# Reordering the first item and the last attention items of an eight-core decoder kernel

## Chip, cores and metric

The kernel runs on the eight cores of one Trainium2 chip, each on its own share of the work, with no exchange between them. The metric is the device time of the slowest core, in microseconds (us).

## What is computed

The input x is 4 sequences of 512 rows by 512. Layer normalisation, then a two-layer decoder whose attention is retention with a decay, then an expert layer quantised to int8, then a gated MLP with a routed part:

```python
x = x + attn_ref(layernorm(x), ...)          # two layers of the following
    xn  = layer_norm(x, g, b)
    ret = msr(xn, Wq[i], Wk[i], Wv[i], Wg[i], Wo[i], ...) + x
    rn  = layer_norm(ret, g, b)
    x   = gelu(rn @ W1[i] + b1[i]) @ W2[i] + b2[i] + ret
x = x + smooth_quant_expert(layernorm(x), ...)
x = x + gated_mlp(layernorm(x), ...)

def msr(...):                                # 8 heads of 64
    scores = einsum('bnhd,bmhd->bhnm', q, k) * D      # D: causal, powers of gamma
    y = group_norm(einsum('bhnm,bmhd->bnhd', scores, v))
    return silu(x @ Wg) * y @ Wo
```

## The kernel before

Every core computes the decoder for one sequence; a batch row lies on two cores, each of which gives half of its tokens at the end. A float32 product is made as three products of parts: every operand is split into a rounded high part and a low part (operand minus high). Weights come by DMA in chunks into two buffers of raw values (`raw_in`, `raw_out`), and are split into `w_in` and `w_out`. Each chunk of input weights has two halves of 1024 columns: in attention the first holds q and k, the rest v and g. The first half's split belongs to POOL (`split_in_high`, `split_in_low`), the rest's high part to ACT (`split_in`) and its low part to DVE, or in the last attention item to POOL (`split_in_rest`). Chunk two of the very first stage is special: ACT rounds its first half itself.

A layer has eight attention items and then eight FFN items (`ITEMS`): pairs of a chunk (two heads, or 512 hidden columns) and a half of the sequence h (256 tokens), in the order (0,0) (1,0) (0,1) (1,1) (2,0) (3,0) (2,1) (3,1). Item n counts over both layers. An item on PE: rows of k and v (`kv_rows`), q (`role`), the values of the item before (`values`), the turn of k (`key_turn`), sums for the group norm of the item before (`sum_turn`), scores, the gate, and state sums (`key_state`). ACT makes high parts and copies (`k_hi`, `y_copy`, `diag_hi`), DVE low parts, masks (`mask_scores`), group norm (`y_sum`, `y_scale`) and layer norm (`ln_stats`, `ln_rows`), POOL powers (`y_pow`, `norm_pow`) and low parts (`diag_low`, v_low, kr_low). Masked scores lie in bank 2 for the first head, in `masked` for the second.

The layer norm of a half goes: statistics and rows on DVE, eight transposes on PE (`ln_turn`), scale and shift into `x_affine` on ACT (`ln_affine`), copy and subtraction into `x_turned` on DVE (`ln_split`, two pairs of tiles). For the first half of the FFN stage this lies in attention item 7, for the second half in FFN item 1; FFN items 0 and 2 are the first to read them. The second half of the kernel's input is normalised in attention item 0 (`input_stats`, `input_var`, `input_rows`), which also shifts the residual in place (`input_resid`).

Each engine runs its instructions in the order of its program, written out by hand; semaphores are counters on which another engine waits. All low parts are one line of a helper (L1135), all three-part products L210, L211 and L212.

## Time and profile before

| | us |
|---|---|
| median of 3 runs | 521.88 (519.18 to 522.76) |
| the profiled execution | 520.16 |
| its span, slowest core (5) | 518.4 |
| spans of cores 0 to 7 | 517.0, 517.6, 517.9, 517.9, 518.1, 518.4, 515.8, 517.7 |
| mean granted clock of cores 0 to 7 | 1.0, 0.996, 0.997, 0.996, 0.993, 0.997, 1.0, 0.997 |
| busy on core 5: PE, DVE, ACT, POOL | 496.1, 356.5, 209.0, 241.9 |

The span is from the first to the last instruction of a core; the time of an execution has a few microseconds around it. In a row of the time line an instruction stands with its start and its duration, and in brackets the idle time of its engine before it and what ended that. PEld is PE's load of weights, which overlaps its products. The item times in this text are read on core 5 unless another is named.

### The profile page before, as it was taken

How to read it: one execution, taken by the hardware profiler on the slowest of the kernel's cores; microseconds unless marked ns; L12 is line 12 of the kernel's file. 1: busy time of each engine (PE TensorE's matmuls, PEld its weight loads, DVE VectorE, ACT ScalarE, POOL GpSimd, SP SyncE). 2: the span in 40 equal slices, each digit the busy share in tenths (PEclk: the TensorE clock that was granted, in tenths of full speed). 3: DMA queues.
4: the chain of work that ended last, by engine and by line, in shares of the span. 5: the costliest groups of instructions: out<-in, count | busy, mean ns of one | idle time of the engine just before them, and what ended most of it. 6: DMA issues, size and time to landing. Idle time of an engine off the chain costs nothing.

```text
span 518.4 us, 8793 instructions; the slowest of 8 cores (515.8 to 518.4 us)
## 1 busy us (share of the span) xinstructions
PE 496.1 (96%) x3506; PEld 438.1 (85%) x3506; DVE 356.5 (69%) x579; ACT 209.0 (40%) x396; POOL 241.9 (47%) x177
## 2 busy tenths in 40 slices
PE   7989999998999999999999899999999889999997
PEld 3889999897999998999999888999986446999986
DVE  5876666768666183866677586587497985788883
ACT  3455545473233222455544545143431641343220
POOL 1435732772554264237536642642564601664751
PEclk9999999999999999999999899999999999999999
DMA  8604205314223001043025484204024000164621
GB/s 223 212 2 122 82 1 150 104 74 162 83 83 102 21 18 64 1 104 101 2 75 169 141 238 151 81 23 142 1 83 121 1 1 1 31 212 124 193 92 40
DMA packets 10616, 47.07 MB, mean 91 GB/s; under 512 B 1744, under 2 KB 2128, under 8 KB 6352
## 3 DMA queue, kind: packets, MB, share of 16 engines
q1 hardware_dynamic: 10288, 46.42, 28.8%
q8 instruction: 28, 0.46, 0.3%
q10 hardware_dynamic: 288, 0.09, 0.1%
q14 instruction: 12, 0.10, 0.1%
HBM read 45.99 MB, written 0.52 MB: 90 GB/s over the span
## 4 chain that ended last, share of the span: by engine, by line
PE 78%; DVE 10%; issue 5%; ACT 2%; POOL 2%; DMA 2%; SPq 0%; POOLq 0%; ACTq 0%; DVEq 0%
PE bank L210 22%; PE bank L212 22%; PE bank L211 21%; PE bank L463 3%; PE bank L420 2%; DMA raw_in<-wa_attn_dram 2%; PE bank L447 1%; DVE x_rows L1178 1%; PE bank L343 1%; PE bank L407 1%; DVE w_in L1135 1%; PE bank L472 1%; PE bank L391 1%; PE bank L450 1%; POOL ffn_hidden L1700 1%
## 5 line engine op out<-in xcount | busy, mean ns | idle before, releaser
L210 PE MATMUL bank<-x_turned,w_in 128*128 128x256 f32 x528 | 152.3, 288 | 1.4 <-DVE x_turned L1135 0.9
L212 PE MATMUL bank<-x_turned,w_in 128*128 128x256 f32 x528 | 149.8, 284 | 0.0
L211 PE MATMUL bank<-x_turned,w_in 128*128 128x256 f32 x528 | 149.8, 284 | 0.0
L210 PEld LDWEIGHTS bank<-x_turned,w_in 128*128 128x128 f32 x528 | 101.4, 192 | 4.6 <-issue 1.4
L1700 POOL TENSOR_TENSOR ffn_hidden<-hidden,one 128x512 fp32r<-128x512 f32 x41 | 51.8, 1267 | 108.9 <-ACT hidden L1020 73.2
L211 PEld LDWEIGHTS bank<-x_turned,w_in 128*128 128x128 f32 x528 | 101.6, 192 | 0.6
L212 PEld LDWEIGHTS bank<-x_turned,w_in 128*128 128x128 f32 x528 | 101.6, 192 | 0.0
L1135 DVE TENSOR_TENSOR ffn_hidden<-hidden,ffn_hidden 128x512 fp32r<-128x512 f32 x41 | 55.1, 1352 | 46.8 <-POOL ffn_hidden L1700 46.8
L210 PE MATMUL bank<-w_out,ffn_hidden 128*128 128x512 f32 x164 | 64.7, 395 | 0.0
L211 PE MATMUL bank<-w_out,ffn_hidden 128*128 128x512 f32 x164 | 64.1, 391 | 0.0
L212 PE MATMUL bank<-w_out,ffn_hidden 128*128 128x512 f32 x164 | 63.9, 390 | 0.0
L1732 POOL TENSOR_TENSOR w_in<-raw_in,w_in 128x1024 fp32r<-128x1024 f32 x23 | 59.9, 2602 | 1.5
L1020 ACT ACTIVATE hidden<-bank,params 128x256 f32<-128x256 f32 x64 | 30.3, 475 | 69.3 <-PE bank L212 69.2
L1700 POOL TENSOR_TENSOR w_in<-raw_in,one 128x1024 fp32r<-128x1024 f32 x23 | 44.4, 1929 | 8.5 <-PE bank L212 4.8
L1135 DVE TENSOR_TENSOR w_in<-raw_in,w_in 128x1024 fp32r<-128x1024 f32 x24 | 44.3, 1848 | 3.0 <-ACT w_in L871 1.7
L887 ACT ACTIVATE w_out<-raw_out 128x1024 fp32r<-128x1024 f32 (+2 forms) x25 | 30.0, 1198 | 23.6 <-PE bank L212 23.6
L210 PE MATMUL bank<-w_in,x_turned 128*128 128x256 f32 x128 | 37.2, 291 | 1.5 <-DVE x_turned L1135 1.3
L1135 DVE TENSOR_TENSOR w_out<-raw_out,w_out 128x1024 fp32r<-128x1024 f32 (+2 forms) x27 | 36.4, 1355 | 3.1 <-ACT w_out L887 2.8
L212 PEld LDWEIGHTS bank<-w_out,ffn_hidden 128*128 128x128 f32 x164 | 30.8, 188 | 6.6
L211 PE MATMUL bank<-w_in,x_turned 128*128 128x256 f32 x128 | 36.1, 282 | 0.0
L212 PE MATMUL bank<-w_in,x_turned 128*128 128x256 f32 x128 | 36.1, 282 | 0.0
L210 PEld LDWEIGHTS bank<-w_out,ffn_hidden 128*128 128x128 f32 x164 | 30.9, 188 | 6.1 <-issue 0.4
(236 smaller groups left out, 914.3 us busy)
## 6 DMA issues: line engine op xcount, KB each, us to landing
raw_in<-wa_mlp_dram SPq DMA_DIRECT2D x9, 1024.0 KB, 7.6
raw_in<-wa_ffn_dram SPq DMA_DIRECT2D x8, 1024.0 KB, 9.2
raw_out<-wb_ffn_dram SPq DMA_DIRECT2D x8, 1024.0 KB, 7.0
raw_in<-wa_attn_dram SPq DMA_DIRECT2D x7, 1024.0 KB, 6.8
raw_out<-wb_mlp_dram SPq DMA_DIRECT2D x9, 512.0 KB, 5.0
raw_out<-wb_attn_dram SPq DMA_DIRECT2D x8, 256.0 KB, 3.0
raw_in<-wa_attn_dram SPq DMA_DIRECT2D x2, 512.0 KB, 8.7
quant_area_attn<-quant_w_dram SPq DMA_DIRECT2D x1, 1024.0 KB, 6.7
```

Source lines behind the costliest of these rows:

```text
L210: pe.matmul(out_, wh, vh, start=start, stop=False)
L211: pe.matmul(out_, wh, vl, start=False, stop=False)
L212: return pe.matmul(out_, wl, vh, start=False, stop=stop)
L343: mm = pe.transpose(bank[banks[k // 2]][:, at_ + t * P:at_ + (t + 1) * P], xn[:, t, k * P:(k + 1) * P], ident[:, :])
L391: mm = pe.transpose(bank[0][:, t * P:(t + 1) * P], krow[:, n % 2, t, :], ident[:, :])
L420: mm = pe.matmul(bank[2 + r][:, j * HALF:HALF + j * P], kT[rows, n % 2, kp, keys], qT[rows, n % 2, qp, rest], start=(kp, qp) == (0, 0), st ...
L463: mm = pe.matmul(y_bank(n)[:, at_:at_ + HEAD], yT[:, r, t * P:(t + 1) * P], centre[:, :], start=True, stop=True)
L887: act.activation(WB[:, g % 2, 0, 0:n], rawB[:, g % 2, 0:n], ACT.Copy).then_inc(s["wb_hi"], 1)
L1020: act.activation(hid[:, ft, :], bank[ft][:, 0:HALF], ACT.Gelu_apprx_tanh, bias=b1[:, l * CHUNKS + c, ft:ft + 1]).then_inc(s["f_gelu"], 1)
L1135: return dve.tensor_tensor(dst, full, f(hi), ALU.subtract)
L1700: return pool.tensor_tensor(hi, full, one[:, 0:1].to_broadcast([P, n]), ALU.mult)
L1732: pool.tensor_tensor(WA[:, g % 2, 1, 0:WSPLIT], rawA[:, g % 2, 0:WSPLIT], f(WA[:, g % 2, 0, 0:WSPLIT]), ALU.subtract).then_inc(s["wa_lo_fi ...
```

## The change

Nothing is computed otherwise and no operation is added or removed except waits. In attention item 0 (n = 0), ACT rounds both halves of chunk two behind the high part of k. DVE masks the scores before it finishes the variance of the second half of the input, and the rows and the residual of that half move into item 1: rows behind the state sum, residual behind the state's low part. In the last attention item of each layer PE turns x ahead of the scores; ACT puts the first two tiles of x_affine ahead of the high parts of the masked scores; DVE puts the masks, the high part of x and the low part of the masked scores ahead of the rest of the split, and `y_sum` of the item before behind it. POOL does `split_in_rest` ahead of v_low. In FFN item 1 POOL waits for the rows of the second half before it rounds hidden values.

```diff
--- before.py
+++ after.py
@@ -533,9 +533,9 @@
                     warm_up(bank[2], 4)
                 if l and i == 0:
                     pe.wait_ge(s["f_gelu"], FT * l * NI)
-                scores(n)
                 if i == NI - 1:
                     ln_turn(2 * l + 1, 0, ATTN_LN_BANKS)
+                scores(n)
                 if i:
                     if h == 0:
                         key_state(n)
@@ -935,9 +935,6 @@
                     y_affine(n - 2)
                 act.wait_ge(s["a_kv"], n + 1)
                 act.activation(krow[:, n % 2, :, :], kv_bank[:, :, 0, :], ACT.Copy).then_inc(s["k_copied"], 1)
-                if n == 0:
-                    act.wait_ge(s["raw_in1"], 16)
-                    act.activation(WA[:, 1, 0, 0:WSPLIT], rawA[:, 1, 0:WSPLIT], ACT.Copy).then_inc(s["wa_hi_first"], 1)
                 if 2 <= i < NI - 1:
                     gated_hi(n - 2)
                 if i and i in SPLIT_IN_AT:
@@ -958,11 +955,15 @@
                 amid = 1 <= i < NI - 1
                 if i == 0:
                     k_hi(n)
+                if n == 0:
+                    act.wait_ge(s["raw_in1"], 16)
+                    act.activation(WA[:, 1, 0, 0:WSPLIT], rawA[:, 1, 0:WSPLIT], ACT.Copy).then_inc(s["wa_hi_first"], 1)
+                    split_in(1)
                 if h == 0:
                     if first_half_index(n):
                         act.wait_ge(s["a_state"], first_half_index(n))
                     act.activation(kR[:, 0, :, :], krow[:, n % 2, :, :], ACT.Copy).then_inc(s["kr_hi"], 1)
-                if i == 0:
+                if l and i == 0:
                     split_in(chunk_of(2 * l, SPLIT_IN_AT[i]))
                 if 1 <= i < NI - 2:
                     y_copy(n - 1)
@@ -988,6 +989,8 @@
                     gate_silu()
                 if i >= 2:
                     y_square(n - 1)
+                if i == NI - 1:
+                    ln_affine(2 * l + 1, 0, ATTN_LN_BANKS, (0, 1))
                 diag_hi(0)
                 if i == NI - 2:
                     y_affine(n - 1)
@@ -995,7 +998,7 @@
                     gated_hi(n - 1)
                 if i == NI - 1:
                     diag_hi(1)
-                    ln_affine(2 * l + 1, 0, ATTN_LN_BANKS)
+                    ln_affine(2 * l + 1, 0, ATTN_LN_BANKS, (2, 3))
                 if i:
                     gate_silu()
                 if i < NI - 2:
@@ -1187,14 +1190,19 @@
             def ln_rows(stage, h):
                 norm_rows(xn, resid(h), "ln", 2 * stage + h + 1)
 
+            def ln_high(stage, h, k):
+                dve.wait_ge(s["ln_affine"], KT * (2 * stage + h) + k + 2)
+                dve.tensor_copy(XT[:, 0, k:k + 2, half_cols(h)], xtmp[:, k:k + 2, :]).then_inc(s["ln_high"], 1)
+
+            def ln_low(stage, h, k):
+                dve.wait_ge(s["ln_high"], KT // 2 * (2 * stage + h) + k // 2 + 1)
+                low(XT[:, 1, k:k + 2, half_cols(h)], xtmp[:, k:k + 2, :], XT[:, 0, k:k + 2, half_cols(h)]).then_inc(s["ln_low"], 1)
+
             def ln_split(stage, h, part=range(0, KT, 2)):
 
-                ln = 2 * stage + h
                 for k in part:
-                    dve.wait_ge(s["ln_affine"], KT * ln + k + 2)
-                    dve.tensor_copy(XT[:, 0, k:k + 2, half_cols(h)], xtmp[:, k:k + 2, :]).then_inc(s["ln_high"], 1)
-                    dve.wait_ge(s["ln_high"], KT // 2 * ln + k // 2 + 1)
-                    low(XT[:, 1, k:k + 2, half_cols(h)], xtmp[:, k:k + 2, :], XT[:, 0, k:k + 2, half_cols(h)]).then_inc(s["ln_low"], 1)
+                    ln_high(stage, h, k)
+                    ln_low(stage, h, k)
 
             def first_split_in():
 
@@ -1318,6 +1326,7 @@
                                   ALU.mult).then_inc(s["v_decayed"], 1)
                 if n == 1:
                     sum_state(0)
+                    input_rows(HT, resid(1), range(HT))
                 if 2 <= i < NI - 1:
                     gated_low(n - 2)
                 if i == NI - 1:
@@ -1332,13 +1341,13 @@
                 low(kT[:, n % 2, 1, :], bank[0][:, 0:HALF], kT[:, n % 2, 0, :]).then_inc(s["k_low"], 1)
                 if n == 1:
                     state_low(0)
+                    input_resid(HT, resid(1), range(HT))
                 if n == 0:
                     dve.wait_ge(s["x_loaded2"], 16)
                     input_stats(HT, resid(1), range(HT))
                 if i == 0:
                     split_in(chunk_of(2 * l, SPLIT_IN_AT[i]))
                 if n == 0:
-                    input_var(HT, range(HT))
                     dve.tensor_scalar(centre[:, :], ident2[:, :], -1.0 / HEAD, None, ALU.add).then_inc(s["centre_set"], 1)
                 elif i == 0:
                     add_out(l * NI - 1, "f_out", "f_added")
@@ -1348,11 +1357,12 @@
                     add_out(n - 2, "a_out", "a_added", (0,))
                 if i == 1:
                     ln_split(2 * l, 1)
-                if i >= 1:
+                if 1 <= i < NI - 1:
                     y_sum(n - 1)
                 if i == NI - 1:
                     mask_scores(n, 0)
                     mask_scores(n, 1)
+                    ln_high(2 * l + 1, 0, 0)
                 if 2 <= i < NI - 1:
                     add_out(n - 2, "a_out", "a_added", (1,))
                 if i < NI - 1:
@@ -1362,17 +1372,18 @@
                     if i >= 1:
                         y_scale(n - 1)
                     mask_scores(n, 1)
+                if n == 0:
+                    input_var(HT, range(HT))
                 dve.wait_ge(s["diag_hi"], 2 * n + 1)
                 low(S_diag[:, 0, 1, :], bank[2][:, 0:SCORED], S_diag[:, 0, 0, :]).then_inc(s["diag_low"], 1)
                 if i == NI - 1:
-                    ln_split(2 * l + 1, 0)
+                    ln_low(2 * l + 1, 0, 0)
+                    ln_split(2 * l + 1, 0, (2,))
+                    y_sum(n - 1)
                     y_scale(n - 1)
                 if n and h == 0:
                     state_low(n)
-                if n == 0:
-                    input_rows(HT, resid(1), range(HT))
-                    input_resid(HT, resid(1), range(HT))
-                elif i == 0:
+                if l and i == 0:
                     ln_rows(2 * l, 1)
                 if i in SPLIT_OUT_ATTN and i < NI - 2:
                     split_out(chunk_of(2 * l, SPLIT_OUT_ATTN[i]))
@@ -1749,6 +1760,7 @@
                     split_in_low(chunk_of(2 * l, SPLIT_IN_AT[i]))
                     norm_pow("ln", 2 * (2 * l + 1) + 1)
                     pool.wait_ge(s["ln_rows"], 2 * (2 * l + 1) + 2)
+                    split_in_rest(chunk_of(2 * l, SPLIT_IN_AT[i]))
                 elif n and i in SPLIT_IN_AT:
                     split_in(chunk_of(2 * l, SPLIT_IN_AT[i]))
                 pool.wait_ge(s["v_hi"], n + 1)
@@ -1762,7 +1774,6 @@
                 if n == 0:
                     input_pow(HT, range(HT))
                 if i == NI - 1:
-                    split_in_rest(chunk_of(2 * l, SPLIT_IN_AT[i]))
                     diag_low(n)
                 if i >= 1:
                     y_pow(n - 1)
@@ -1785,6 +1796,7 @@
                     split_in(chunk_of(2 * l + 1, SPLIT_IN_AT[i]))
                 if i == 1:
                     norm_pow("ln", 2 * (2 * l + 1) + 2)
+                    pool.wait_ge(s["ln_rows"], 2 * (2 * l + 1) + 3)
                 if i == NI - 1:
                     if l == LAYERS - 1:
                         norm_pow("qn", 0)
```

## Rows read from the trace of the kernel before

**Rows 1.** The page, busy time of each engine and its share of the span.

```profile
PE 496.1 (96%) x3506; PEld 438.1 (85%) x3506; DVE 356.5 (69%) x579; ACT 209.0 (40%) x396; POOL 241.9 (47%) x177
```

**Rows 2.** Waits of PE, core 5: us in total, times, longest.

```profile
PE bank L343 <- DVE x_rows L1178: 3.1, 2, 1.5
...
PE bank L447 <- DVE attn_work L1135: 1.9, 2, 0.9
PE bank L447 <- DVE state_sum L1294: 1.6, 1, 1.6
```

**Rows 3.** Time line, ACT, first item, core 5: start, duration, instruction.

```profile
17.18 1.05 ACT L940 ACTIVATE w_in<-raw_in 128x1024 fp32r<-128x1024 f32 x1
...
18.93 0.38 ACT L915 ACTIVATE attn_work<-bank 128x256 fp32r<-128x256 f32 x1
...
19.50 1.06 ACT L881 ACTIVATE w_in<-raw_in 128x1024 fp32r<-128x1024 f32 x1
```

**Rows 4.** Time line, POOL, first item, core 5.

```profile
18.31 2.38 POOL L1807 TENSOR_TENSOR w_in<-raw_in,w_in 128x1024 fp32r<-128x1024 f32 x1 [9.79 <-ACT w_in L940]
```

**Rows 5.** Time line, DVE, items 0 to 2, core 5.

```profile
21.27 1.23 DVE L1135 TENSOR_TENSOR w_in<-raw_in,w_in 128x1024 fp32r<-128x1024 f32 x1
...
27.14 1.00 DVE L1245 TENSOR_SCALAR resid<-resid,mean_var,in_rstd 128x512 f32<-128x512 f32 x2
...
28.39 0.58 DVE L1294 TENSOR_REDUCE state_sum<-bank 64x64 f32<-64x128 f32 x2
...
32.18 0.43 DVE L1195 CAST x_turned<-x_affine 128x512 fp32r<-128x512 f32 x1 [0.29 <-ACT x_affine L897]
...
36.05 0.42 DVE L1259 TENSOR_TENSOR y_rows<-bank,y_rstd 128x256 f32<-128x256 f32 x1 [0.16 <-POOL y_rstd L1704]
```

**Rows 6.** Time line, PE, items 1 and 2, core 5.

```profile
22.55 0.19 PEld L210 LDWEIGHTS bank<-w_in,x_turned 128*128 128x128 f32 x1 [0.32 <-DVE w_in L1135]
...
29.23 0.35 PE L447 MATMUL bank<-attn_work 128*128 128x256 f32 x1 [1.62 <-DVE state_sum L1294]
...
36.53 0.44 PE L472 MATMUL bank<-ident,y_rows 128*128 128x128 f32 x2
```

**Rows 7.** Time line, DVE, the seam of layer 0, core 5.

```profile
98.93 2.26 DVE L1253 SCALAR_TENSOR_TENSOR y_var_eps<-y_square_sums,decays 128x4 f32<-128x4 f32 x1
...
111.93 1.47 DVE L1135 TENSOR_TENSOR w_in<-raw_in,w_in 128x1024 fp32r<-128x1024 f32 x1 [0.19 <-ACT w_in L881]
...
122.76 2.43 DVE L1178 TENSOR_SCALAR x_rows<-resid,mean_var,rstd 128x512 f32<-128x512 f32 x2 [0.81 <-POOL rstd L1709]
...
128.65 0.69 DVE L1135 TENSOR_TENSOR x_turned<-x_affine,x_turned 128x512 fp32r<-128x512 f32 x1
```

**Rows 8.** Time line, POOL, the seam of layer 0, core 5.

```profile
98.80 2.38 POOL L1720 TENSOR_TENSOR w_in<-raw_in,w_in 128x1024 fp32r<-128x1024 f32 x1
...
109.90 2.41 POOL L1732 TENSOR_TENSOR w_in<-raw_in,w_in 128x1024 fp32r<-128x1024 f32 x1
...
122.70 2.22 POOL L1700 TENSOR_TENSOR ffn_hidden<-hidden,one 128x512 fp32r<-128x512 f32 x2
```

**Rows 9.** Core 4: time line of ACT and PE at the first item, and a stretch.

```profile
16.97 1.06 ACT L940 ACTIVATE w_in<-raw_in 128x1024 fp32r<-128x1024 f32 x1 [1.68 <-DMA raw_in<-wa_attn_dram]
...
19.48 0.91 PE L420 MATMUL bank<-attn_work 64*128 64x256 f32 x12 [2.09 <-DVE attn_work L1135]
...
18.00:30.00 12.00, 9.86 (x73) 9.65 (x74) 10.33 (x24) 5.08 (x14) 7.63 (x7) 0.86 0.36 128
```

**Rows 10.** Time line, PE, the seam of layer 0, core 5.

```profile
102.84 0.38 PE L447 MATMUL bank<-attn_work 128*128 128x256 f32 x1 [0.93 <-DVE attn_work L1135]
...
105.99 0.36 PE L210 MATMUL bank<-x_turned,w_in 128*128 128x256 f32 x1
...
125.34 1.06 PE L343 MATMUL bank<-ident,x_rows 128*128 128x128 f32 x8 [1.52 <-DVE x_rows L1178]
...
129.71 0.28 PE L210 MATMUL bank<-x_turned,w_in 128*128 128x256 f32 x1
```

**Rows 11.** Stretch of core 5: us, busy by engine, PEclk, DMA share, GB/s.

```profile
290.00:296.00 6.00, 5.89 (x37) 5.92 (x38) 1.91 (x5) 2.70 (x5) 2.93 (x3) 0.72 0.68 206
```

## The prediction

> **What bounds the kernel now.** I read the page first: PE is busy 496.1 of 518.4 us and the next engine, DVE, far less [rows 1]. So a change to the order of ACT, DVE and POOL can pay only where PE stands still, or where its clock has fallen. The second view is what PE waited for [rows 2]. Three of its entries lie in the places that are edited: 3.1 us in two waits of the token-row transposes for the normalised rows, 1.9 us in two waits of the values for the low part of the masked scores, 1.6 us in one wait of the values for the state sum. The two waits are one per layer, so "per layer" below is the seam from the last attention item (7) into FFN items 0 to 2. The third view is the time line, engine by engine, on core 5, the slowest: what the waited-for engine did before.
>
> **First item.** Why the values of item 0 came late: item 1 began at 22.55, values(0) was reached 1.62 us before 29.23, so at 27.61 [rows 6]; DVE was still shifting the second half of the residual (1.00 us from 27.14) and did the state sum only at 28.39 [rows 5]. The edit puts the state sum ahead of input_rows and input_resid. That wait of 1.62 us goes. What is late next?
>
> (a) Chunk two. Before, ACT rounded its first half at 17.18, in a gap; on core 5 it held nobody up. Now it is issued behind k_hi, which ended at 18.93+0.38 = 19.31 [rows 3]. Rounding (1.05 each, starts overlapping by 0.1) then ends at 20.26 for the first half and about 21.25 for the rest. POOL's subtraction of the first half (2.38 us, [rows 4]) runs from 20.33 to 22.71. DVE's subtraction of the rest (1.23 us, [rows 5]) could begin at 21.3, but falls inside POOL's. Do the two exclude each other? The rows of the seam say so: DVE's four-element y_var_eps took 2.26 us while POOL's 1024-column subtraction ran from 98.80 to 101.18, and ended 0.01 us behind it; the same kind of DVE subtraction as here, issued at 111.93, took 1.47 us beside POOL's that ended at 112.31 [rows 7, 8]. The Trainium skill, SBUF — State Buffer, section "Who interferes with whom", states it as an exclusive port that a DVE instruction with two SBUF inputs shares with GpSimd: who starts first keeps it for the whole instruction. By that rule, which these rows bear out, the edit works against itself here; without it DVE would end at about 22.6. So DVE runs 22.71 to 23.94 and item 1 begins at 24.0, 1.45 us later than before. From the start of item 1 to the values is 27.61-22.55 = 5.06 us of PE work, which gives 29.05: of 1.62 us only 0.2 is left.
>
> (b) input_resid (1.00 us) now stands between the state's low part and the split of x in item 1. DVE had about 0.3 us of idle time there, so the split, y_sum and y_scale of item 0 come 0.7 later relative to the values. y_rows ended at 36.05+0.42 = 36.47 and PE transposed it at 36.53 [rows 5, 6], with no slack: +0.7.
>
> Core 5: -0.2+0.7 = +0.5 us. Other cores differ, since the load of chunk two lands at other times: on core 4 ACT stood 1.68 us for it with q_hi queued behind, and PE waited 2.09 us at the scores [rows 9]. There q, v and k no longer wait; the same working (k_hi ends near 17.3, item 1 at 22.0, was 23.0; values at 27.05, were near 29.0; +0.7) gives -1.3. The metric is the slowest core, and 5 is one of those that gain nothing: I take +0.3, with -1.3 and +0.5 as ends. The moved input_var (tiny operations) and the masks ahead of it cost nothing: PE needs scores(0)'s low part only at values(0), over 3 us later. The state sum needs v_decayed of item 1 as before.
>
> **Last attention items.** PE: the eight transposes of x run ahead of the scores. They filled 0.87 us behind them; ahead of them they also cover the 0.30 us in which the scores waited for q_low. So scores end 0.44 later than before and the gate starts 0.45 earlier. ACT turns the first two tiles into x_affine before the masked scores' high part; DVE masks as soon as the scores end, because y_sum, whose second operation was stuck behind POOL until 101.19, has gone behind the split [rows 7]. From the scores' end at 99.6: masks to 100.7, high copy of x to 101.05, low part of the first masked scores to 101.6. The values wait till 101.65, not 102.84 [rows 10]. POOL's low part of the other half ends near 102.35 (it took 1.0 us) and delays DVE's low x of tiles 0 and 1 until then: 103.0. Tiles 2 and 3 follow at 104.05. FFN's first product takes up its second pair of tiles at 104.1; before, 105.99 [rows 10]: 1.9 us gained at that point.
>
> POOL: split_in_rest (2.38 us) now runs before v_low, from 97.15 to 99.5; v_low is then ready at 100.2, and the values want it at 101.07. Its two waits on ln_rows hold nothing else back before that. SP's next load of input weights waits for this subtraction and is issued 1.6 us earlier, far from being needed.
>
> Then the gain is given back in part. y_sum(6) now ends at 104.7, y_pow at 105.7, POOL's rounding of chunk five's first half (1.89) at 107.6, y_pow(7) 108.85, its subtraction 111.25 (before: 109.90+2.41 = 112.31, [rows 8]). DVE's subtraction of the rest, behind it in the port, ends at 112.5 (before 113.40, [rows 7]). FFN item 1 needs both: it starts about 1.2 us earlier, not 1.9, and the gate of item 7, the output weights' rounding and everything DVE does up to the norm of the second half move by 0.85.
>
> Norm of the second half: x_rows took 2.43 us [rows 7] for two operations whose like take 1.00, since POOL rounded hidden from 122.70 [rows 8]. The new POOL wait on ln_rows removes that: 1.43 us. x_rows ends at 125.19-1.43-0.85 = 122.9; PE gets there at 122.4, and waits 0.5 where it waited 1.52 before [rows 10]. But behind POOL's wait now stands the rounding of hidden (2.22 us for two, [rows 8]), for which DVE's two low parts of hidden wait (1.28), and the split of x stands behind those in DVE's queue. POOL 122.95 to 125.1, DVE to 126.3, then two pairs of copy and subtraction (2.15): tiles 2 and 3 at 128.5. Before: 128.65+0.69 = 129.34, and PE took them up at 129.71 [rows 7, 10]. So FFN item 2 gets its second pair 1.2 us earlier. The bound has gone from PE's wait for rows to DVE's queue. Taking instead that a neighbour's end comes 0.2 earlier or 0.3 later gives 0.9 to 1.4 per layer. I take 1.3, two layers: -2.6. The bounds of one layer: 0, if DVE's chain does not move (then the rounding, which the wait puts behind x_rows, gives exactly the 1.43 back), and 1.9+1.5 = 3.4, if PE is never held by that chain.
>
> **Clock.** Behind the gaps of item 7 the granted clock of core 5 was 0.72 on average over 290 to 296 [rows 11], a part of it at 1.2 instead of 2.4 GHz: 6.0*(1-0.72) = 1.7 us of PE work lost. It does not follow every gap: layer 0 of this core shows none. The gaps before FFN shrink from about 2 to under 1 us, which speaks for fewer falls; but the first item now has a gap of 24.0-22.2 = 1.8 us before item 1 on core 5 (item 0 ended 0.32 before 22.55, [rows 6]), and core 4's 2.09 us was followed by a clock of 0.86 over 18 to 30 [rows 9, 11]. I take -0.4 from both, ends -1.7 and +1.7.
>
> **Sum.** +0.3-2.6-0.4 = -2.7 us. The profiled execution took 520.16 us (span 518.4), which becomes 517.5; the runs' median, 521.88, lies 1.72 above, and I carry the difference over: 519.2.
>
> **Rivals.**
> 1. The seams are bound by PE alone: 3.4 us each. For it: DVE's idle spots in front of the split; against: four DVE and POOL operations in series there, worked out above. +0.3-6.8-0.4: 515.0. Chance 0.12.
> 2. The clock stays up on every core at the seams and in the first item: 1.3 us more, 517.9. Chance 0.17.
> 3. POOL's and DVE's subtractions of chunk two overlap: item 1 starts at 22.75, the values at 27.8, and the first item gives -0.7 instead of +0.3: 518.2. The rows of the seam speak against it. Chance 0.08.
> 4. The edits to the seam move waits only (bound 0 per layer): the rounding of hidden takes back what x_rows gains, and the earlier start of FFN is lost at chunk five. +0.3-0.4: 521.8. Chance 0.15.
> 5. Slower: at the end of POOL's subtraction of chunk two (22.71) not DVE but POOL's next two, v_low and the low part of kR (0.74+0.73), take the port. DVE then ends at 25.4, values come at 30.5, 1.2 later than before, y_scale's 0.7 follows, and a gap of 3 us on PE brings the clock down (1.7): +3.6-2.6 = +1.0, 522.9. Deciding point: who is next at the port. The row at 111.93 shows DVE next although POOL's own next instruction was ready, hence only 0.06.
> Forecast: 0.40; 0.02 for anything else.
>
> **Range and chances.** Leaving out rivals 1 and 5 with their surroundings, 0.8 lies between 515.6 and 522.0. A measurement of this kernel tells about 1% from no change (5.2 us). Faster by more than that, below 516.7: rival 1 and the low tail of 2, 0.15. Slower, above 527.1: 0.02. Between: 0.83.
>
> **What would show it.** First item: the values' wait for the state sum gone; DVE's and POOL's subtractions of chunk two back to back, item 1 starting at 24.0 on core 5; a new wait of 0.7 us at the transposes of y of item 0. Seams: the scores' wait gone, the values' wait for the low part about 0.4, FFN's second pair at -1.9; x_rows at 1.0 us; the transposes' wait 0.5; a new wait, about 1.1 in all, at FFN item 2's first tiles. I am wrong if that last wait is missing (rival 1), or if item 1 starts before 23 on core 5 (rival 3).

## The result and the profile after

The changed kernel took **515.25 us** (median of 6, 514.95 to 515.43), the kernel before 522.25 (median of 6): ratio 0.9876, 95% interval 0.9852 to 0.9900. The forecast was 519.2 us with a range of 515.6 to 522.0, so the time lies 0.35 us outside the range on its fast side. In some executions the cores of one die run at a lower clock and take some per cent longer; the medians, ratios and means here are without them.

The page after (core 7, the slowest, span 513.3 us): PE's busy time is that of [rows 1] within 0.1 us, so nothing was saved in its work; the 5.1 us of span that are gone were time in which TensorE stood or ran slow.

```profile
PE 496.0 (97%) x3506; PEld 436.4 (85%) x3506; DVE 354.6 (69%) x579; ACT 209.0 (41%) x396; POOL 240.7 (47%) x177
```

What PE waited for, core 5 (us in total, times, longest). Against [rows 2]: the 3.1 us for rows are 0.6, the values' 1.9 and 1.6 are gone, and the new waits of the first item, 1.4 and 0.6, stand there.

```profile
PE bank L210 <- DVE x_turned L1138: 1.7, 3, 0.7
PE bank L210 <- DVE w_in L1138: 1.4, 1, 1.4
PE bank L343 <- DVE x_rows L1181: 0.6, 2, 0.3
PE bank L472 <- DVE y_rows L1267: 0.6, 1, 0.6
```

To compare traces whose input landed at other times, I read three marks of ACT: item 0's k_rows, item 0's y_affine (L904), and the ninth hidden of a layer, which is FFN item 2's first. Time line of ACT, core 5, before and then after:

```profile
16.90 0.38 ACT L937 ACTIVATE k_rows<-bank 128x256 f32<-128x256 f32 x1 [3.18 <-PE bank L212]
...
37.61 0.52 ACT L904 ACTIVATE bank<-bank,params 128x256 f32<-128x256 f32 x1
...
130.63 0.47 ACT L1020 ACTIVATE hidden<-bank,params 128x256 f32<-128x256 f32 x1 [0.82 <-PE bank L212]
```

```profile
15.50 0.38 ACT L937 ACTIVATE k_rows<-bank 128x256 f32<-128x256 f32 x1 [3.19 <-PE bank L212]
...
36.40 0.52 ACT L904 ACTIVATE bank<-bank,params 128x256 f32<-128x256 f32 x1
...
127.73 0.48 ACT L1023 ACTIVATE hidden<-bank,params 128x256 f32<-128x256 f32 x1 [1.92 <-PE bank L212]
```

"First" (first to second mark) is 20.71 before and 20.90 after on this core; over the eight cores before it is 20.7 to 22.4, 21.4 on average (the 22.4, on core 4, has a fall of the clock in it; without one it is at most 22.0), after it is 20.90 on all. "Seam" (second to third) is 93.02 and 91.33; from the third mark to its like in layer 1, which holds the other seam, it is 185.17 before and 183.55 after on cores without a fall of the clock. That is 1.65 us per layer. From there to the end both take the same.

First item, core 5, time lines of POOL, DVE and PE. All times here are 1.40 us earlier than in [rows 3 to 6] by the landing alone. POOL's and DVE's subtractions of chunk two stand back to back; POOL's next instruction, which was ready, comes last (it takes 1.72 us, its like in item 1 takes 0.73).

```profile
18.93 2.40 POOL L1819 TENSOR_TENSOR w_in<-raw_in,w_in 128x1024 fp32r<-128x1024 f32 x1 [11.23 <-ACT w_in L960]
21.28 1.72 POOL L1767 TENSOR_TENSOR attn_work<-v_decayed_rows,attn_work 128x256 fp32r<-128x256 f32 x1
```

```profile
19.89 2.52 DVE L1138 TENSOR_TENSOR w_in<-raw_in,w_in 128x1024 fp32r<-128x1024 f32 x1
```

```profile
22.46 0.39 PE L210 MATMUL bank<-w_in,x_turned 128*128 128x256 f32 x1 [1.42 <-DVE w_in L1138]
...
27.36 0.28 PE L447 MATMUL bank<-attn_work 128*128 128x256 f32 x1
...
35.33 0.44 PE L472 MATMUL bank<-ident,y_rows 128*128 128x128 f32 x2 [0.55 <-DVE y_rows L1267]
```

The seam of layer 0, core 5: DVE, POOL, PE. Add 1.21 us (37.61 less 36.40) to set them against [rows 7, 8, 10].

```profile
98.53 0.57 DVE L1292 TENSOR_TENSOR bank<-bank,causal 128x384 f32<-128x384 f32 x1 [1.60 <-PE bank L420]
...
100.27 1.47 DVE L1138 TENSOR_TENSOR x_turned<-x_affine,x_turned 128x512 fp32r<-128x512 f32 x1
...
108.87 1.96 DVE L1138 TENSOR_TENSOR w_in<-raw_in,w_in 128x1024 fp32r<-128x1024 f32 x1 [0.19 <-ACT w_in L881]
...
120.20 1.00 DVE L1181 TENSOR_SCALAR x_rows<-resid,mean_var,rstd 128x512 f32<-128x512 f32 x2 [0.81 <-POOL rstd L1720]
```

```profile
95.90 2.37 POOL L1731 TENSOR_TENSOR w_in<-raw_in,w_in 128x1024 fp32r<-128x1024 f32 x1 [1.12 <-DVE x_rows L1181]
...
103.41 1.01 POOL L1715 TENSOR_TENSOR y_rstd<-y_var_eps,minus_half 128x4 f32<-128x4 f32 x1 [2.22 <-DVE y_var_eps L1261]
104.38 1.89 POOL L1711 TENSOR_TENSOR w_in<-raw_in,one 128x1024 fp32r<-128x1024 f32 x1
...
107.35 2.40 POOL L1743 TENSOR_TENSOR w_in<-raw_in,w_in 128x1024 fp32r<-128x1024 f32 x1
```

```profile
102.95 0.35 PE L210 MATMUL bank<-x_turned,w_in 128*128 128x256 f32 x1
...
110.89 0.39 PE L210 MATMUL bank<-x_turned,w_in 128*128 128x256 f32 x1
...
121.35 1.06 PE L343 MATMUL bank<-ident,x_rows 128*128 128x128 f32 x8 [0.31 <-DVE x_rows L1181]
...
125.68 0.35 PE L210 MATMUL bank<-x_turned,w_in 128*128 128x256 f32 x1 [0.51 <-DVE x_turned L1138]
...
126.74 0.35 PE L210 MATMUL bank<-x_turned,w_in 128*128 128x256 f32 x1
```

**The clock.** Behind the seam of layer 0 on core 1, before (columns as in [rows 11]) and after:

```profile
104.00:112.00 8.00, 7.88 (x54) 7.91 (x55) 2.99 (x8) 4.58 (x8) 4.93 (x4) 0.79 0.07 28
```

```profile
104.00:112.00 8.00, 8.00 (x61) 7.42 (x61) 5.54 (x10) 5.14 (x11) 7.90 (x6) 1.00 0.00 0
```

Before, PE is busy in that stretch at a mean clock of 0.79, a part of it at 1.2 in place of 2.4 GHz; such a core's seam mark is 94.2, not 93.0, so a fall costs 1.2 us here (in other runs up to 2.9: e17, core 3). Six of the profile's 16 seams (8 cores, 2 layers) have one, and core 4 has one in the first item (0.57 over 20 to 24 us); after, there is none in either place.

### The profile page after: what moved, and what is told of

The parts are those of the page before. It is cut to its first block, busy times and chain, and to the rows that moved or that the text cites. A ratio compares the mean times of both kernels' runs of the same rounds, so it can differ in the third digit from the quotient of the medians.

```text
span 513.3 us, 8796 instructions; the slowest of 8 cores (512.2 to 513.3 us)
## 1 busy us (share of the span) xinstructions
PE 496.0 (97%) x3506; PEld 436.4 (85%) x3506; DVE 354.6 (69%) x579; ACT 209.0 (41%) x396; POOL 240.7 (47%) x177
## 4 chain that ended last, share of the span: by engine, by line
PE 77%; DVE 8%; issue 6%; POOL 5%; ACT 2%; DMA 1%; SPq 0%; POOLq 0%; DVEq 0%
PE bank L210 22%; PE bank L212 21%; PE bank L211 21%; PE bank L420 2%; PE bank L463 2%; POOL ffn_hidden L1711 2%; DMA raw_in<-wa_attn_dram 1%; PE bank L447 1%; PE bank L407 1%; DVE ffn_hidden L1138 1%; POOL y_rstd L1715 1%; DVE w_in L1138 1%; PE bank L343 1%; DVE x_turned L1138 1%; PE bank L472 1%
## 5 line engine op out<-in xcount | busy, mean ns | idle before, releaser
L1138 DVE TENSOR_TENSOR ffn_hidden<-hidden,ffn_hidden 128x512 fp32r<-128x512 f32 x41 | 56.7, 1392 | 49.9 <-POOL ffn_hidden L1711 49.9
L1138 DVE TENSOR_TENSOR w_in<-raw_in,w_in 128x1024 fp32r<-128x1024 f32 x24 | 46.6, 1943 | 3.0 <-ACT w_in L871 1.7
```

The costliest lines, as they stand in the source:

```text
L1138: return dve.tensor_tensor(dst, full, f(hi), ALU.subtract)
```

## The experiments

"Clean" is the mean span of the cores whose mean granted clock is 0.999 or more; "fallen" counts the others, one for each core of each execution. Before, 53 executions: clean 516.64, slowest core 520.02 on average. After, 11 executions (the 6 above and 5 more of the same kernel beside the experiments): clean 512.78, slowest 513.72. Those 5 were to decide whether six executions without a fall had been luck: if so, the time would lie near 517, if not, at 515.0 to 515.7. Their median is 515.59. The first mark and the seam mark of layer 0 are of cores without a fall; where a range stands, it is over all eight cores, fallen ones too.

| kernel | us | ratio (95%) | first | seam | clean span | fallen |
|---|---|---|---|---|---|---|
| before | 521.67 | | 20.7 to 22.4 | 93.02 | 516.64 | 242 of 424 |
| change | 515.28 | 0.9876 (0.9852, 0.9900) | 20.90 | 91.36 | 512.78 | 3 of 88 |
| e1 first item alone | 519.90 | 0.9969 (0.9945, 0.9993) | 20.90 | 93.0 | 516.17 | 37 of 72 |
| e2 seams alone | 518.53 | 0.9932 (0.9908, 0.9956) | 20.7 to 22.9 | 91.38 | 513.22 | 23 of 48 |
| e3 POOL wait alone | 520.63 | 0.9973 (0.9944, 1.0002) | 20.7 to 24.4 | 92.66 | 516.11 | 25 of 64 |
| e4 gap filled | 521.35 | 0.9988 (0.9966, 1.0010) | 20.7 to 23.8 | 93.02 | 516.59 | 18 of 40 |
| e5 no POOL wait | 516.78 | 0.9900 (0.9872, 0.9927) | 20.90 | 91.69 | 513.76 | 4 of 48 |
| e6 residual late | 514.75 | 0.9867 (0.9847, 0.9886) | 20.39 | 91.43 | 512.27 | 0 of 40 |
| e7 chunk two on DVE | 514.19 | 0.9851 (0.9825, 0.9877) | 19.95 | 91.38 | 511.93 | 0 of 48 |
| e8 x split first | 513.52 | 0.9836 (0.9808, 0.9865) | 20.90 | 90.30 | 510.87 | 1 of 40 |
| e10 y sums first | 514.36 | 0.9866 (0.9843, 0.9889) | 20.90 | 90.91 | 511.96 | 2 of 40 |
| e11 turn behind | 515.84 | 0.9888 (0.9867, 0.9909) | 20.90 | 91.73 | 513.51 | 1 of 40 |
| e12 POOL's rest behind | 515.49 | 0.9885 (0.9857, 0.9913) | 20.90 | 91.36 | 512.79 | other chip |
| e14 affine late | 516.08 | 0.9891 (0.9864, 0.9918) | 20.91 | 91.82 | 513.67 | other chip |
| e17 both orders undone | 518.10 | 0.9953 (0.9933, 0.9973) | 20.90 | 92.23 | 514.68 | 22 of 88 |
| e9 all four | 511.83 | 0.9811 (0.9790, 0.9833) | 19.45 | 90.35 | 509.32 | 0 of 32 |
| e16 the same as e9 | 511.87 | 0.9815 (0.9786, 0.9843) | 19.45 | 90.33 | 509.40 | 1 of 32 |
| e13 all and y sums first | 511.70 | 0.9808 (0.9784, 0.9832) | 19.45 | 89.88 | see below | other chip |
| e15 the same as e13 | 510.66 | 0.9791 (0.9763, 0.9818) | 19.45 | 89.85 | 508.33 | 1 of 40 |

("Before" and "change" are medians over the 53 and the 11 executions; each ratio is against executions of the kernel before on the same chip. "Other chip": its mean clock sat at 0.994 or 0.998 on several cores in many executions of every kernel, so falls aren't counted there.)

**e1 and e2, the two parts apart.** e1 is the kernel before with the edits of attention item 0 and 1 alone (chunk two's rounding on ACT; input_var, input_rows and input_resid on DVE at their new places); e2 has the rest.

> The first item's edits alone, seams as before. Both theories agree on the item: from the k rows of item 0 to the first y_affine about 20.9 us on every core, where the kernel before has 20.7 on cores with an early chunk two and up to 22.4 with a late one. Theory A (waits only: the gain of the whole change is the sum of the waits that go): about 1 us faster at most, 521 to 522. Theory B (most of what the forecast missed is falls of the clock behind the gaps of attention item 7): these falls stay, mean clocks of 0.993 to 0.997 on several cores, and the time is within 1.5 us of before.

> The seams' edits alone (last attention items and the POOL wait in FFN item 1), first item as before. Theory A: 1.65 us per layer of waits, 3.3 us faster, 519. Theory B: also no fall of the clock at either seam, mean clocks 0.999 to 1.0 unless a core falls in the first item, 5 to 6.5 us faster, 516 to 517.

Clean cores: -0.47 and -3.42, together -3.89, where the change has -3.86. Slowest core: -1.6 (518.47) and -3.5 (516.48), together -5.1, where the change has -6.3. Neither time fits one expectation: e1 is 1.8 us faster than before and keeps its falls, e2 is 3.1 us faster (theory A: 3.3) and has none at the seams (theory B). In the profiles e1's falls are all at the seams (six of 16), e2's all in the first item (0.91 over 20 to 40 us on three cores). So each part clears its own place, and the slowest of eight cores keeps a fall as long as one place has them; that is where the 1.2 us more of the two together can come from, since the clean cores' gains simply add.

**e3, POOL's wait alone, on the kernel before; e5, the change without it.**

```
                 norm_pow("ln", 2 * (2 * l + 1) + 2)
+                pool.wait_ge(s["ln_rows"], 2 * (2 * l + 1) + 3)
```

> Only the POOL wait on the rows of the second half in FFN item 1, added to the kernel before. x_rows falls from 2.43 to 1.0 us. If the rounding of hidden gives that back (forecast's bound of 0 per layer), FFN item 2 takes up its second pair within 0.4 us of before and the time is 521 to 522.5; if PE alone is the bound there, 1.4 us per layer, 519.5. Theories A and B both say that the clock falls stay.

> Change without POOL's new wait on ln_rows ahead of the rounding of hidden. On the kernel before this wait alone gave 0.35 us per layer. If it gives in the changed kernel what the prediction worked out (x_rows 2.43 to 1.00 us, of which the rounding takes a part back), the time is 0.7 to 1.5 us above the changed kernel's, x_rows at layer 0 takes about 2.4 us again and the transposes behind it wait about 1.5. Rival: with the seam's DVE chain now earlier, x_rows and the rounding no longer meet, and nothing changes (0 us).

Per layer -0.36 and +0.33: of the 1.43 us that x_rows gains, the rounding behind the wait takes back 1.1. In e5 on core 5 both are to be seen, and the gap of 1.75 us brings no fall of the clock, in either layer of any core:

```profile
120.97 2.43 DVE L1181 TENSOR_SCALAR x_rows<-resid,mean_var,rstd 128x512 f32<-128x512 f32 x2 [0.81 <-POOL rstd L1720]
```

```profile
123.56 1.07 PE L343 MATMUL bank<-ident,x_rows 128*128 128x128 f32 x8 [1.75 <-DVE x_rows L1181]
```

**e4, the values' gap filled** on the kernel before with three matmuls of 512 columns whose result nobody reads.

```
             if i == NI - 1:
+                warm_up(bank[0], 3)
                 values(n)
```

> The kernel before with three extra matmuls of 512 columns (0.65 us, result unused) on PE ahead of the values of the last attention item: they fill the gap in front of the wait for the masked scores' low part and remove no wait. Theory A: no faster, 522 to 523. Theory B: the clock no longer falls at the seams, mean clocks 0.998 to 1.0 on most cores, 1.2 us less for each fall saved on the slowest core, 519 to 521.

The wait at the values fell from 0.93 to 0.26 us, the seam mark stayed at 93.02, and none of 16 seams fell. The time did not follow, against the expectation: in the profile five cores fell in the first item, and one is enough. That the filled gap removed the falls at the seams is not shown either: e3 has all three gaps of before, 0.30, 0.92 and 0.43 us, and none of its 16 seams fell in its profile.

**e6, e7: the first item's two new waits.** e6 puts input_resid behind item 1's masked scores in DVE's queue. e7 gives DVE the subtraction that POOL had:

```
-            pool.tensor_tensor(WA[:, 1, 1, 0:WSPLIT], rawA[:, 1, 0:WSPLIT], f(WA[:, 1, 0, 0:WSPLIT]),
-                               ALU.subtract).then_inc(s["wa_lo_first"], 1)
...
+                    low(WA[:, 1, 1, 0:WSPLIT], rawA[:, 1, 0:WSPLIT], WA[:, 1, 0, 0:WSPLIT]).then_inc(s["wa_lo_first"], 1)
                 if i == 0:
                     split_in(chunk_of(2 * l, SPLIT_IN_AT[i]))
```

> Change, with the shift of the second half's residual (two operations, 1.00 us) behind item 1's masked scores in DVE's queue. The prediction charged its new place +0.7 us at the transposes of y of item 0; the trace of the changed kernel has a wait of 0.55 us there. If that is its price, the first item gets 0.4 to 0.7 us shorter (20.9 to about 20.3 from item 0's k_rows to its y). Rival: y_rows is held by something else that ends then (POOL's y_pow, ACT's squares): less than 0.2 us.

> Change, with the low part of chunk two's first half made by DVE (two subtractions one behind the other, ahead of the statistics of x) in place of POOL's 2.4 us. If the exclusion of POOL's and DVE's subtractions sets the start of item 1 (1.42 us of wait on core 5), DVE ends its two at about 22.0, item 1 starts without a wait, and the first item gets 1.0 to 1.4 us shorter (20.9 to about 19.7 from item 0's k_rows to its y). Rival: the subtraction's end is not what counts; the y rows of item 0 are bound by DVE's queue (masks, rows and residual of the second half), and the gain at item 1's start is lost by the y transposes: less than 0.3 us.

-0.51 and -0.95 us. The first is as expected, the second just under its 1.0 to 1.4. In e7 DVE does both subtractions in 2.36 us, less than one took beside POOL's (2.52), and the wait of item 1 goes from 1.42 to 0.26; 0.66 come back at the transposes behind x_rows:

```profile
19.15 2.36 DVE L1138 TENSOR_TENSOR w_in<-raw_in,w_in 128x1024 fp32r<-128x1024 f32 x2 [0.52 <-ACT w_in L960]
```

```profile
21.57 0.39 PE L210 MATMUL bank<-w_in,x_turned 128*128 128x256 f32 x1 [0.26 <-DVE w_in L1138]
...
28.50 1.09 PE L343 MATMUL bank<-ident,x_rows 128*128 128x128 f32 x8 [0.66 <-DVE x_rows L1246]
```

e7 also takes away what the change's remaining falls follow. Ten profiles (the change's two, e1, e5, e8, e10, e11, e12, e14, e17) have its order of the first item, 80 cores in all. On 76 of them the wait ahead of item 1 is 1.41 to 1.47 us and none falls there; on four (two in the change's second profile, one each in e8 and e11) it is 1.83 to 2.12, and all four fall, with a first mark of 22.8 to 23.1 for 20.9. There DVE stood for the second half of x to land, with the subtraction queued behind its statistics; the change's second profile, core 4, DVE and PE:

```profile
19.86 1.29 DVE L1220 BATCH_NORM_STATS2 stats<-resid 128x6 f32<-128x512 f32 x2 [1.51 <-DMA resid<-x_rows_dram]
```

```profile
23.13 0.39 PE L210 MATMUL bank<-w_in,x_turned 128*128 128x256 f32 x1 [2.10 <-DVE w_in L1138]
```

In e7 the subtractions stand ahead of the statistics, and the wait is 0.26 or 0.27 us on all eight cores.

**e8, the split of x ahead of hidden's low parts** in FFN item 1 (`ln_split(2 * l + 1, 1)` moved ahead of the loop over j).

> Change, with the split of the second half's normalised x (tiles 0 to 3) ahead of the low parts of hidden in DVE's queue of FFN item 1. If that queue holds FFN item 2's first product, as the prediction says (0.51 us of wait there on core 5, and the wait for POOL's rounding ahead of it), the seam gets 0.4 to 0.8 us shorter per layer, 0.8 to 1.6 in all. Rival: the low parts of hidden are then late for the second product of item 0 or 1, or x_affine ends no earlier than the split starts now: 0 to +1 us.

-1.06 us per layer, more than the 0.4 to 0.8 expected: DVE's queue was the bound there, and the low parts of hidden had slack.

**e10, e11, e12, e14: the seam's edits undone one at a time.** e10 has y_sum ahead of the masks, e11 the transposes behind the scores, e12 POOL's split_in_rest behind v_low, e14 x_affine and its high copy in one piece.

> Change, with the sums of y's squares ahead of the masks again in the last attention item. The prediction: POOL's rounding and subtraction of 1024 columns (2.4 us) hold the second, tiny operation of y_sum, with the masks queued behind it. In the changed kernel POOL's subtraction runs from 95.9 to 98.3 and the scores end near 98.5, so theory A says that y_sum ends ahead of the masks or 0.5 us into them: +0.0 to +0.5 us per layer. Rival (this order is where the seam's gain is): +1 to +1.5 us per layer, 2 to 3 in all, and falls of the clock behind the gap come back.

> Change, with TensorE's transposes of x behind the scores of the last attention item again, all else as changed. If the transposes' place gives the gain (x_affine and its high part earlier, the wait for q_low covered), the seam gets 0.8 to 1.6 us longer per layer, 1.6 to 3.2 in all, with a wait of 1 us or more at the values or at FFN's first tiles. Rival: the order on DVE and POOL is enough, since the masks end earlier by the 0.9 us that x_affine comes later: less than 0.4 us per layer. If gaps of about 1 us bring the clock down, falls (a granted clock of 0.997 and less over an execution) return on a third of the cores; the changed kernel has had 2 in 88.

> Change, with POOL's subtraction of 1024 columns (split_in_rest) behind v_low again, ahead of the masked scores' low part. Theory A (the prediction's): its early place is what frees DVE's low x and the values; behind v_low it runs from about 97.0 to 99.4, diag_low follows as now at 100.2, and little changes: 0 to 0.3 us per layer. Theory C (what is left of the seam's 1.65 us once the POOL wait, 0.30, and the place of the transposes, 0.35, are taken off, about 1.0 to 1.5 us, comes from this place): 1.0 us or more per layer, with a wait of the values or of FFN's first tiles, and falls of the clock behind it on some cores.

> Change, with ACT's x_affine in one piece behind the masked scores' high parts again and DVE's high copy of the first two tiles back in the split. Theory D (the gain that is left comes from this halving: FFN's first tiles ready 0.9 to 1.4 us earlier): +0.7 to +1.4 us per layer, as a wait ahead of FFN's first product. Theory A: TensorE has the values to do till 102 anyway; x_affine then runs from 99.1 to 101.1 and the split from 99.8 to 102.9: +0.3 to +0.6 us per layer.

Undone, they cost -0.45 (the old order gains, which neither expectation had), +0.37, 0.00 and +0.46 us per layer. With the 0.33 of POOL's wait these sum to 0.71, of a seam's gain of 1.65, so single undoings do not account for it. In e10, core 5, y_var_eps waits for POOL's subtraction (95.76 to 98.14) only till 98.15, before the scores end, and POOL gets y_pow and the rounding of chunk five 1.5 to 2.3 us earlier than in the change; FFN item 1 and all behind it follow by 0.45:

```profile
97.55 0.60 DVE L1261 SCALAR_TENSOR_TENSOR y_var_eps<-y_square_sums,decays 128x4 f32<-128x4 f32 x1
```

```profile
101.01 1.46 POOL L1714 TENSOR_TENSOR y_rstd<-y_var_eps,minus_half 128x4 f32<-128x4 f32 x1
102.74 1.89 POOL L1710 TENSOR_TENSOR w_in<-raw_in,one 128x1024 fp32r<-128x1024 f32 x1 [0.28 <-DVE x_turned L1138]
```

**e17, both orders undone together**: y_sum first and split_in_rest late.

> Change, with both orders undone at once: POOL's subtraction of 1024 columns behind v_low, and the sums of y's squares ahead of the masks. Singly, the first cost 0.00 us per layer and the second gave 0.47. Theory E (the two are substitutes: each alone takes the sums' tiny second operation out from behind POOL's subtraction, so undoing one shows nothing): together they bring the operation of 2.26 us back, masks end near 101, the values wait about 1 us, FFN's first tiles too, and the seam is 0.7 to 1.3 us longer than the changed kernel's 91.36, with falls of the clock at the seams on some cores. Theory F (they add as they did singly, or the transposes and the halved x_affine are the whole gain): 0.4 to 0.5 us shorter per layer, no falls.

+0.87 us per layer, where singly they gave -0.45 and 0.00, so theory E holds. Core 4: the operation on four elements takes 2.27 us again, and the values wait 1.38 us:

```profile
97.00 2.27 DVE L1261 SCALAR_TENSOR_TENSOR y_var_eps<-y_square_sums,decays 128x4 f32<-128x4 f32 x1
```

```profile
96.86 2.39 POOL L1730 TENSOR_TENSOR w_in<-raw_in,w_in 128x1024 fp32r<-128x1024 f32 x1
```

```profile
101.06 0.38 PE L447 MATMUL bank<-attn_work 128*128 128x256 f32 x1 [1.38 <-DVE attn_work L1138]
```

and the clock falls on six of 16 seams, as before. It does not fall on every core that waits so long: in layer 0 all eight wait 1.38 to 1.40 us, five fall, and core 4 is one of the three that don't. On core 3, which does:

```profile
100.00:104.00 4.00, 2.62 (x19) 2.15 (x18) 3.97 (x8) 2.81 (x7) 2.42 (x2) 0.98 0.46 147
104.00:108.00 4.00, 4.00 (x20) 3.83 (x19) 0.52 (x2) 2.10 (x3) 1.89 (x1) 0.50 0.29 117
```

**e9, e13, e15, e16: the best.** e9 joins e6, e7 and e8 and puts input_var behind the statistics of x; e13 adds e10's order; e15 is e13 and e16 is e9 once more, on one chip.

> Change, with the four things found since together: low part of chunk two's first half on DVE (gave 0.95 us), the split of the second half's x ahead of hidden's low parts (1.07 us per layer), the residual's shift late, and input_var directly behind the statistics of x, ahead of the masks (its lateness made a wait of 0.66 us at item 1's transposes). By sums of waits: the first item 20.9 to about 19.0 us, the seams 91.38 to 90.3, 4.0 us less in all, with no fall of the clock on over nine in ten of the core's executions: near 511.5 us, ratio 0.979. Rival: the gains of the first item do not add (bound by ACT's and DVE's rounding queue before item 1): 512.5.

> The four edits of the best kernel so far (511.8 us; first item 19.45, seams 90.35 us) with the sums of y's squares ahead of the masks again (which gave 0.48 us per layer by itself). If the two meet the same wait (FFN item 1's start by chunk five, then DVE's queue), they add only in part: 0.3 to 1.0 us less, 510.9 to 511.5 us. Rival: no gain beside the moved split: 511.8.

> The same kernel as before (e13), now beside the one without its last edit. In its first run layer 0's seam was 0.47 us shorter (89.88), but in layer 1, with TensorE never idle over 282 to 310, the granted clock was 0.81 for some 14 us on one die, and the layer 1.1 us longer there. If that fall belongs to the chip that ran it, it is absent elsewhere and the time is 510.7 to 511.2 us, 0.7 to 1.0 below its neighbour. If it belongs to the kernel (no gap left in layer 1), all cores of a die show it again, with 0.993 to 0.998 over the execution, and the two are level at 511.5 to 511.9.

> The neighbour: the sums of y's squares behind the split, as in the changed kernel, else the same. 511.5 to 511.9 us with a clean clock, as in its first run; if it shows the 0.81 too, the fall belongs to the chip and not to the missing gap of 0.3 us ahead of the transposes.

Side by side, e15 and e16: 510.66 and 511.87 us (clean 508.33 and 509.40), 0.5 per layer. e15 is 2.1% below the kernel before on its chip, where the change is 1.2% below: **some 4.6 us better than the change**. In e13's run, on the other chip, the time was no better than e9's (511.70 and 511.83, against the expectation), for the gain was lost in layer 1: at 0.81 for some 14 us on all four cores of a die (0.92 over 290 to 298 on the other), with PE busy all the time; core 5, 2 us each:

```profile
292.00:294.00 2.00, 2.00 (x18) 1.96 (x18) 1.85 (x2) 1.56 (x3) 0.38 (x1) 1.00 0.99 339
...
296.00:298.00 2.00, 2.00 (x18) 2.00 (x17) 1.97 (x5) 0.48 (x1) 0.00 (x0) 0.81 0.72 188
...
306.00:308.00 2.00, 2.00 (x17) 2.00 (x16) 2.00 (x3) 0.51 (x2) 0.00 (x0) 0.81 0.00 0
...
310.00:312.00 2.00, 2.00 (x19) 2.00 (x18) 0.69 (x1) 0.48 (x1) 0.74 (x1) 1.00 0.93 270
```

## Why the prediction was wrong

It forecast -2.7 us (+0.3 first item, -2.6 seams, -0.4 clock). Measured, from clean and slowest cores: **-0.5, -3.4 and -2.4**, -6.3 in all. The waits named were the right ones; three terms were mis-sized. They make 3.6 of the 3.95 us between 519.2 and 515.25; 0.2 of the rest is that the forecast started from 521.88, where the median over 53 executions is 521.67.

**Clock, 2.0 of the 3.6 us missed.** The step that failed is "I take -0.4 from both": it priced a fall on one core in one trace. The time is the slowest of eight cores, and before, 242 of 424 core executions had a fall of about 1.2 us or more. Each of the 53 executions had at least one, and 44 had a core at 0.993 or less, which is some 2 us or more above the clean mean. So the slowest core lay 3.4 us above the clean mean, after the change 0.9; the slowest clean core lies 0.6 and 0.7 above it, so nearly all of the 2.4 is clock. The price of one fall, 1.7 us in the prediction, was too high: on core 5 in layer 1 it was 1.2 (186.4 for 185.2 to the third mark). Clocks of 0.993 to 0.997 on six of eight cores stood in the profile before; they were not used. The worry that item 1's new gap would bring falls came true on 3 of 88 core executions, the two in a profile behind a wait of 2.0 and 2.1 us, not the 1.4 of core 5. That the new orders remove the falls is shown by the profiles together: at the seam 18 of 64 where DVE's masks come late (before, e1, e3, e17), none of 224 in the 14 profiles with the new order of the seam or a variant of it, e13 and e17 aside; in the first item 13 of 32 in its old order, 4 of 80 in the new one. Which of the waits of 0.30, 0.93 and 0.43 us at the seam brings them, and why a core falls in one execution and not in the next, stays open (e3, e4). Rival 2, the clock kept everywhere, nearly happened, but its 1.3 us was too small for the same reason.

**First item, 0.8.** On core 5 the working held: item 1 at 23.86 on the scale of [rows 6] (forecast 24.0), values at 28.76 (29.05), no wait there; back to back on DVE and POOL, so rivals 3 and 5 fell; the residual's place cost 0.51 (0.7; e6). In all +0.2 on this core, forecast +0.5. What was wrong is the choice of core: "5 is one of those that gain nothing" is true, but five others had marks 0.6 to 1.5 us above the 20.90 that all have now, and the mean over cores is -0.5. DVE's subtraction, issued beside POOL's, ended 1.08 us behind it, and that the waiting DVE then goes ahead of POOL's ready next instruction is shown by the 1.72 us of the latter. The Trainium skill, SBUF — State Buffer, section "Who interferes with whom", says that whichever of the two takes the shared ports first holds them for its whole instruction. The trace agrees within 0.15 us: such a subtraction takes 1.22 us alone (the changed kernel, at 12.85).

**Seams, 0.8.** The scores' wait is gone, the values' too (forecast 0.4), FFN's second pair came 1.83 us earlier (1.9), x_rows took 1.00, the transposes wait 0.31 (0.5), and FFN item 2's first tiles wait 0.51 (about 1.1): the bound did move to DVE's queue, as e8 shows. But "everything DVE does up to the norm moves by 0.85" was 1.36: on the scale of [rows 8] POOL's subtraction ended at 110.96, not 111.25, and DVE's 1.08 behind it, not 1.25, at 112.04. That makes 1.65 per layer of 1.3; rival 1 (3.4, FFN never held by that chain) is out, although its 515.0 us is near the time: the nearness is luck. Rival 4 is out too. The prediction's chain does start from the late y_sum (its 104.7), but gives the order no price of its own; it costs 0.45 per layer (e10), and its service, the masks freed from POOL's subtraction, is done by POOL's early split_in_rest alone. The two orders are substitutes: without both the seam is 0.87 longer (e17), and the early split_in_rest alone is the best of the four.

## What to carry to other kernels

A kernel on eight cores is as slow as its unluckiest core: count the clock's falls on all cores over several runs, and price an edit that clears one place of gaps by whether another place remains. When two edits attack one wait, undo them singly and together: each alone may look worthless, and one may cost more than it gives. An instruction on a few elements with two operands in SBUF, issued beside a long one of POOL, can hold up all that stands behind it until the long one ends: DVE's operation on four elements took 2.27 us beside POOL's 2.39 (e17), 0.16 alone (the changed kernel). An operation that waits for a load delays all that is queued behind it, so look at the cores where the load lands late (0.7 us more of wait, and a fall each time).

## What the runs showed of the hardware

- A wait of 1.38 us at the values (e17) was followed by a granted clock of 0.50 over 104 to 108 us on core 3, and by none below 1.00 on core 4; one of 1.75 us at the transposes (e5) by none on any core. The size of the gap alone does not tell.
- A second kind of fall: 0.81 for some 14 us, flat and not a mix of the two levels, on all four cores of a die, with PE busy all the time, in e13 on one chip and not in e15, the same kernel, on another.
